# Three half tiles behind the full ones in a routed expert network, and ScalarE's logarithm of a layer norm straight from the variance

## The chip, the cores and the metric

The kernel runs on one core of one Trainium2 chip (trn2). The metric is the device time of one execution in microseconds. TensorE does the matrix products, VectorE and ScalarE the elementwise work and the reductions, GpSimd (POOL in the profile) small vector work and the indirect DMAs, and SyncE issues most other DMAs. The engines run their own instruction streams and wait for each other by semaphores.

## The reference, cut to what matters

The input is 8 sequences of 512 tokens with 256 features. The first layer is attention with 16 heads of 16 features and a gated memory; its output is added to the input and normalised. The second is a network of four experts with 1,024 hidden units, of which every token uses two.

```python
x = layernorm(x + attention(x))            # (x - mean) / sqrt(var + 1e-5), over 256 features
logits = x @ wr + br                       # 4 experts
topk_vals, topk_idx = top_k(logits, 2)
gates = softmax(topk_vals)
h = gelu(x @ w1[e] + b1[e])                # for every expert e
y = h @ w2[e] + b2[e]
c = (gelu(b1) @ w2 + b2); c_sum = c.sum(0)
ffn = sum_k gates[k] * (y[topk_idx[k]] - c[topk_idx[k]] + c_sum)
out = layernorm(x + ffn)
```

## The kernel before, in words

**Attention.** A step of the attention (`step`, run by `schedule`) handles three sequences at once: it prepares the queries and the row maxima of one, does scores and values of the one before, and output projection, first layer norm and routing of the one before that. The list `stages_of_a_step` sets the order in which each engine runs the stages, by hand; each engine keeps that order strictly. There are nine such steps (0 to 8); what then remains of the last sequence is spread over the expert network (`stages_of_the_tail`).

The first layer norm has the stages `layernorm` 0 to 3 on VectorE and `seed` on ScalarE. Part 0 takes statistics of four blocks (L1832) and joins them (L1836). Part 1 adds 1e-5 to the four variances (L1841). ScalarE takes the logarithm and the exponential of -0.5 times it (L1066, L1068), a first value of 1/sqrt(var + 1e-5). Parts 2 and 3 refine it by one Newton step (L1844 to L1852). Between them VectorE finds row maxima of scores (`late_maxima`, `maxima`; L1926) in banks that TensorE fills (L1366), and TensorE turns them into rows (L1381); it splits the next queries (L1637).

**Experts.** After routing, each token's row is written into its two experts' regions of `slots` by indirect DMAs (`scatter`, L844). The experts' rows are then worked off in tiles of 256 rows. There are at most 8192 / 256 + 3 = 35 tiles, since each of the four experts may leave a part tile; a table gives every tile its expert, the row from which it starts, and how many of its first rows another tile has done already. The table's first 25 entries are made early, the last 12 after the last batch is routed (`late_table`, parts 0 to 4, in steps 18 to 20).

A step `t` of `ffn_schedule` runs the first layer of tile t (`first_layer`, L1518: 8 hidden blocks, each 6 float16 products of 256 columns, since weights and rows are split in a high and a low part) and, block by block between them, the second layer of tile t-1 (`second_layer`, L1531: also 6 products of 256 columns a block). After the fourth block TensorE transposes the rows of tile t+1 (`rows_of`, L1262), which SyncE has loaded (`load_rows`, L654) once VectorE has finished the gates of tile t-1 (`row_gates`, L2073 to L2085). ScalarE takes two Gelus a block (L1181, L1185), VectorE their difference (L2098). The output rows are scaled (L2129, L2135) and added to `sums` in memory by GpSimd's indirect DMAs (L950). Steps 0 to 22 are written out, 23 to 32 are a loop, 33, 34 and the closing step 35 are written out.

**The end.** The last two tiles are "kept": they are not added in memory. A matrix that tells which of their rows belong to the same token (`same`, L2090) sums them on TensorE (`kept_sums`, L1507), while their tokens' rows of `sums`, as they are after tile 32, are gathered (L986). SyncE loads all of `sums` when the adds up to tile 32 have landed; statistics (L2154), scaling and stores (L762) follow. Last, GpSimd stores the four kept blocks by indirect DMAs over the rows that they replace (L997), waits for them and ends with a DRAIN (L178).

Of the kernel before, what the change touches and what calls it, by code (L numbers as in the profile page):

```python
# [10 lines left out]
ALU = mybir.AluOpType  # L11
AX = mybir.AxisListType

P = 128
# [24 lines left out]
UNROLLED = EARLY - 2  # L39
# [4 lines left out]
KEPT = 2  # L44
FIRST_KEPT = TILES - KEPT
KEPT_BLOCKS = KEPT * ROWS // P
# [38 lines left out]
def stages_of_the_tail():  # L85
# [22 lines left out]
        (19, 0): [("late_table", 1)], (19, 1): [("late_table", 2)], (20, 0): [("late_table", 3)], (20, 1): [("late_table", 4)],  # L108
    }
# [65 lines left out]
def attention_and_ffn(nc, x_tok, x_tr, w_proj, qk_bias, v_bias, mem_bias, gate_bias, mem_scale, iter_mix, decay_logits, w_out,  # L175
                      out_bias, w_route, b_route, w_1, b_1, w_2, b_2, out):
    ctx = ExitStack()
    with ctx:  # L178
# [91 lines left out]
        token_kept, at = carve(arena_b, at, (KEPT, ROWS // P), I32)  # L270
        again, at = carve(arena_b, at, (ROWS // P,), F32)
        first_seen, at = carve(arena_b, at, (KEPT, ROWS // P), F32)
        from_place, at = carve(arena_b, at, (KEPT, ROWS // P), F32)
        place_kept, at = carve(arena_b, at, (KEPT, ROWS // P), F32)
        token_out, at = carve(arena_b, at, (KEPT, ROWS // P), I32)
# [7 lines left out]
        same, at = carve(arena_a, 4 * E * CHUNKS * CHUNK, (KEPT_BLOCKS, KEPT * ROWS), F32)  # L283
# [97 lines left out]
        mean_var = sb("mean_var", [P, C, 2], F32)  # L381
        rs = sb("rs", [P, 4, C], F32)
# [116 lines left out]
        def ffn_schedule(eng, tile, before_late):  # L499
# [28 lines left out]
        assert UNROLLED % 2 and not (FIRST_KEPT - UNROLLED) % 2 and KEPT == 2  # L528
# [19 lines left out]


# [6 lines left out]
        def _(sp):  # L556
# [95 lines left out]
            def load_rows(t, par):  # L652
                first = sp.value_load(tab_i[0:1, 1, bass.ds(value(t), 1)], min_val=0, max_val=E * REGION - ROWS)
                sp.dma_start(rows_x[par], slots[bass.ds(first, ROWS), :].rearrange("(r p) d -> p r d", p=P)).then_inc(rows_x_in[par], 16)  # L654
# [70 lines left out]
            def tile(t, par, up, down):  # L725

                if up:
# [5 lines left out]
                    if not kept(t):  # L733
# [29 lines left out]
            sp.wait_ge(out_s, 16 * len(UNITS_STORED))  # L763


        @block.gpsimd
        def _(pool):
# [45 lines left out]
            def later_constants():  # L813
# [11 lines left out]
                pool.wait_ge(route_set, 15)  # L825
# [137 lines left out]
            def places_of_kept_rows():  # L963

                pool.wait_ge(same_done, KEPT_BLOCKS + 1)
                pool.tensor_scalar(place_kept[:, :, :], lane[:, :].rearrange("p (k m) -> p k m", k=KEPT), float(N), None, ALU.add).then_inc(kept_chain, 1)
                pool.tensor_scalar(again[:, :], again[:, :], -1.0, 1.0, ALU.mult, ALU.add).then_inc(kept_chain, 1)
                for k in range(KEPT):
                    x = rows_x[(FIRST_KEPT + k) % 2]
# [1290 lines left out]
```

## Time and profile before

| | |
|---|---|
| median of 3 runs | 1076.24 us (1074.39 to 1084.21) |
| the profiled execution | 1078.08 us, span 1076.4 us |
| granted TensorE clock, mean | 0.953 |
| TensorE busy | 948.3 us (88%), 8038 products |
| VectorE busy | 737.6 us (69%) |
| ScalarE busy | 602.9 us (56%) |
| GpSimd busy | 443.4 us (41%) |

A busy time is a share of a span with very different stages. The attention runs to some 620 us, the expert network to 1036 us, then comes the second layer norm with no products. A timeline row gives the start of a group of instructions and its length; in square brackets stands the idle time ahead of it and who ended it. Products are pipelined, so that the distance of two starts, not the length of one, tells what a product costs. The profiled execution is slower by 1.84 us than the median.

### The profile page before, as it was taken

Reading aid. Unit: us, or ns where it says so; the run is one execution under the profiler, and the core shown is the slowest. Engines: PE = TensorE matmul, PEld = TensorE weight load, DVE = VectorE, ACT = ScalarE, POOL = GpSimd, SP = SyncE. Lnnn points to the kernel's source line nnn. Section 1 sums busy time; section 2 is a strip of 40 time slices with the busy share of each in tenths; the row PEclk is TensorE's granted clock in tenths of the full one; section 3 lists DMA queues with packets and bytes.
Section 4 is the critical chain, followed back from the end, with each engine's and each line's share of the span. In section 5 each row is a group of like instructions: output and inputs, shape, how many; then the busy total and the mean of one; then the engine's idle time right before and its main releaser. Section 6 shows DMA issues by size and latency. Waiting matters only on the chain. (4 is left out here: it accounts for less than half of the span.)

```text
span 1076.4 us, 26814 instructions
## 1 busy us (share of the span) xinstructions
PE 948.3 (88%) x8038; PEld 688.6 (64%) x8039; DVE 737.6 (69%) x2668; ACT 602.9 (56%) x1358; POOL 443.4 (41%) x398
## 2 busy tenths in 40 slices
PE   3698998996998997989879889999989989999970
PEld 1244656554655564565545668888879869989860
DVE  4637797794896885978968658876545655555563
ACT  4155563552563554545535668776676656666653
POOL 6437064273353552654544633332322433223243
PEclk9789999899999998999989989999999989999995
DMA  4784103223114033032030453232323322323264
GB/s 144 243 215 141 31 22 127 53 62 129 33 60 120 22 100 80 2 124 56 21 134 7 138 187 83 48 51 47 50 46 60 71 51 52 49 49 49 41 203 159
DMA packets 60852, 90.38 MB, mean 84 GB/s; under 512 B 8700, under 2 KB 50192, under 8 KB 59696
## 3 DMA queue, kind: packets, MB, share of 16 engines
q1 hardware_dynamic: 45336, 62.20, 19.8%
q0 software_dynamic: 14112, 22.42, 10.8%
q10 hardware_dynamic: 1280, 4.19, 1.1%
q8 instruction: 67, 1.10, 0.4%
q14 instruction: 57, 0.47, 0.1%
HBM read 52.79 MB, written 35.86 MB: 82 GB/s over the span
## 5 line engine op out<-in xcount | busy, mean ns | idle before, releaser
L1926 DVE CUSTOM_DVE_ANT_0 junk<-sm,mask_ts 128x512 bf16<-128x512 f32 (+3 forms) x512 | 220.3, 486 | 60.0 <-PE sm L1366 57.7
L1110 ACT ACTIVATE arena_b<-st 128x512 f32<-128x512 f32 x320 | 180.7, 598 | 139.2 <-PE st L1328 95.1
L950 POOL DMA_INDIRECT sums<-arena_b x66 | 110.1, 1667 | 275.0 <-DVE arena_b L2135 264.7
L2098 DVE TENSOR_TENSOR arena_b<-arena_b 128x256 f16<-128x256 f32 x280 | 116.3, 427 | 110.6 <-ACT arena_b L1185 106.7
L1326 PE MATMUL st<-arena_a 128*128 128x384 f16 (+3 forms) x512 | 129.8, 310 | 28.7 <-issue 18.6
L1366 PE MATMUL sm<-arena_a 128*128 128x512 f16 (+3 forms) x512 | 113.7, 311 | 13.7 <-DVE maxes L1926 6.6
L1518 PE MATMUL sm<-arena_b,arena_a 128*128 128x256 f16 x840 | 115.8, 274 | 3.5 <-issue 3.3
L1518 PE MATMUL st<-arena_b,arena_a 128*128 128x256 f16 x840 | 116.2, 276 | 1.7 <-ACT arena_b L1185 1.6
L1531 PE MATMUL pv<-arena_a,arena_b 128*128 x864 | 116.7, 273 | 0.0
L1531 PE MATMUL sm<-arena_a,arena_b 128*128 x816 | 112.6, 274 | 2.5 <-issue 2.4
L1346 PE MATMUL pv<-arena_b 128*32 128x512 f32 (+3 forms) x1024 | 96.9, 470 | 10.5 <-ACT arena_b L1110 8.4
L1326 PEld LDWEIGHTS st<-arena_a 128*128 128x128 f16 x512 | 51.1, 100 | 85.0 <-issue 40.0
L1181 ACT ACTIVATE arena_b<-sm,arena_b 128x256 f32<-128x256 f32 x140 | 66.8, 477 | 67.9 <-PE sm L1518 49.7
L1181 ACT ACTIVATE arena_b<-st,arena_b 128x256 f32<-128x256 f32 x140 | 66.7, 476 | 61.1 <-PE st L1518 41.6
L844 POOL DMA_INDIRECT slots<-res,slot_i x64 | 62.8, 981 | 89.7 <-DVE slot_i L1915 72.3
L1328 PE MATMUL st<-mask_st,ident_b 128*128 128x128 bf16 x512 | 97.4, 224 | 0.0
L1518 PEld LDWEIGHTS sm<-arena_b,arena_a 128*128 x840 | 82.5, 98 | 14.5 <-issue 4.4
L1518 PEld LDWEIGHTS st<-arena_b,arena_a 128*128 x840 | 82.5, 99 | 13.3 <-issue 3.3
L1531 PEld LDWEIGHTS pv<-arena_a,arena_b 128*128 128x128 f16 x864 | 84.4, 98 | 9.9
L1531 PEld LDWEIGHTS sm<-arena_a,arena_b 128*128 128x128 f16 x816 | 80.1, 98 | 13.1 <-issue 3.5
L1366 PEld LDWEIGHTS sm<-arena_a 128*128 128x128 f16 x512 | 41.7, 99 | 59.3 <-DVE maxes L1926 30.0
L1284 PE MATMUL ms<-arena_b 128*128 128x208 f16 (+2 forms) x576 | 70.8, 275 | 3.4 <-DVE zs L2008 3.1
(335 smaller groups left out, 1752.2 us busy)
## 6 DMA issues: line engine op xcount, KB each, us to landing
arena_b<-slots SPq DMA_DIRECT2D x35, 260.0 KB
arena_a<-w SPq DMA_DIRECT2D x8, 1024.0 KB, 5.9
arena_b<-x_tr SPq DMA_DIRECT2D x8, 512.0 KB, 4.4
q_rows<-arena_b SPq DMA_DIRECT2D x32, 128.0 KB
k_rows<-arena_b SPq DMA_DIRECT2D x32, 128.0 KB
arena_a<-q_rows SPq DMA_DIRECT2D x32, 128.0 KB
arena_a<-k_rows SPq DMA_DIRECT2D x32, 128.0 KB
res<-x_tok POOLq DMA_DIRECT2D x8, 512.0 KB, 6.8
```

What stands on the lines that cost most here:

```text
L950: pool.indirect_dma_start(sums, bass.IndirectOffsetOnAxis(ap=token_now[:, 1 - par, m:m + 1], axis=0), y_out[1 - par][:, m, :], None, compu ...
L1110: act.activation(probs[:, q, :], st_ps[piece % 2][:, :], ACT.Exp, scale=SCORE_SCALE).then_inc(exp_done, 1)
L1181: act.activation(g_32[:, hc % 4, :], u_bank(hc)[:, 0:ROWS], ACT.Gelu, bias=b1_now[:, par, hc:hc + 1], scale=1.0 / W_SCALE).then_inc(gelu_d ...
L1284: last = pe.matmul(out, xs[b_par][:, kc, shift:shift + P], ws[:, kc, cols:cols + n_cols], start=start and kc == 0 and n == 0, stop=kc == K ...
L1326: pe.matmul(out[:, at:at + width], ks[:, h % 2, h // 2, s * P:(s + 1) * P], qs[:, h // 2, s * P:T], start=m == 0, stop=False, skip_group_c ...
L1328: last = pe.matmul(out[:, at:at + P], ident_b[:, :], mask_st[:, :], start=False, stop=True, skip_group_check=True)
L1346: last = pe.matmul(out[32 * hl:32 * hl + 32, s * P:T], v_aug[:, s, 4 * g + hl, :], probs[:, slot, col:col + width], start=cls == 0, stop=c ...
L1366: last = pe.matmul(sm_ps[n % 3][:, at:at + width], qs[:, j, tile * P:(tile + 1) * P], ks[:, p, j, 0:width], start=m == 0, stop=True, skip_ ...
L1518: last = pe.matmul(u_bank(hc)[:, 0:ROWS], w_by_expert[:, up_expert, at:at + P], xs[par][:, kc, :], start=kc == 0 and n == 0, stop=kc == KC ...
L1531: last = pe.matmul(y_ps[1 - par][:, m * D:(m + 1) * D], gs[1 - par][:, hc, m * P:(m + 1) * P], w_by_expert[:, down_expert, at + lo * CHUNK ...
L1926: last = dve.tensor_tensor_reduce(junk[:, n % 3, at:at + width], sm_ps[n % 3][:, at:at + width], mask_ts[:, T - width:T], 1.0, NEG, ALU.ad ...
L2098: dve.tensor_tensor(g_lo[par][:, hc, :], g_32[:, hc % 4, :], g_hi[par][:, hc, :], ALU.subtract).then_inc(hid_done, 1)
```

## The change

Tiles 32, 33 and 34 become half tiles of 128 rows; full are 0 to 31. Counted in halves of 128 rows, the experts need at most 8192 / 128 + 3 = 67 of them, which is 2 x 32 + 3; each expert has full tiles and at most one half tile. Where the halves are too many or too few for three, a full tile is cut in two, and the table says so. All three half tiles are kept. The adds in memory end with tile 31. The late table becomes longer, gets a sixth part in step 21, and the written out steps end with 21. The first layer norm loses L1841, and ScalarE's logarithm reads the variance with a bias of 1e-5. SyncE takes over GpSimd's last wait.

```diff
-UNROLLED = EARLY - 2
+UNROLLED = EARLY - 3
+HALVES = E - 1
+LATE_FULL = TILES - HALVES - EARLY
-KEPT = 2
-FIRST_KEPT = TILES - KEPT
-KEPT_BLOCKS = KEPT * ROWS // P
+FIRST_KEPT = TILES - HALVES
+KEPT_BLOCKS = HALVES
+KEPT_ROWS = KEPT_BLOCKS * P
...
+        (21, 0): [("late_table", 5)],
...
-            with eng.Fori(0, (FIRST_KEPT - UNROLLED) // 2) as k:
+            with eng.Fori(0, (FIRST_KEPT - 2 - UNROLLED) // 2) as k:
...
-            for t in range(FIRST_KEPT, TILES):
+            for t in range(FIRST_KEPT - 2, TILES):
...
+        def rows_in_tile(t):
+            return P if kept(t) else ROWS
+        def row_blocks(t):
+            return (slot_of(t),) if kept(t) else (0, 1)
...
-                sp.dma_start(rows_x[par], slots[bass.ds(first, ROWS), :].rearrange("(r p) d -> p r d", p=P)).then_inc(rows_x_in[par], 16)
+                to = rows_x[par] if rows == ROWS else rows_x[par][:, slot_of(t):slot_of(t) + 1, :]
+                sp.dma_start(to, slots[bass.ds(first, rows), :].rearrange("(r p) d -> p r d", p=P)).then_inc(rows_x_in[par], 16)
...
             sp.wait_ge(out_s, 16 * len(UNITS_STORED))
+            sp.wait_ge(kept_moved, 32 * KEPT_BLOCKS)
...
+                pool.memset(eps[:, :], LN_EPS).then_inc(route_set, 1)
-                pool.wait_ge(route_set, 15)
+                pool.wait_ge(route_set, 16)
...
             for n in range(KEPT_BLOCKS):
-                pool.indirect_dma_start(out, bass.IndirectOffsetOnAxis(ap=token_out[:, n // 2, n % 2:n % 2 + 1], axis=0), rows_kept[:, n, 0:D], None).then_inc(kept_moved, 16)
-            pool.wait_ge(kept_moved, 32 * KEPT_BLOCKS)
+                pool.indirect_dma_start(out, bass.IndirectOffsetOnAxis(ap=token_out[:, n:n + 1], axis=0), rows_kept[:, n, 0:D], None).then_inc(kept_moved, 16)
...
                 def seed(_):
-                    act.wait_ge(var_done, n_of(i - 1))
-                    act.activation(rs[:, 2, :], rs[:, 0, :], ACT.Ln).then_inc(seed_log, 1)
+                    act.wait_ge(var_done, n_of(4 * (i - 1)))
+                    act.activation(rs[:, 2, :], mean_var[:, :, 1], ACT.Ln, bias=eps[:, 0:1]).then_inc(seed_log, 1)
...
-                        act.activation(g_32[:, hc % 4, :], u_bank(hc)[:, 0:ROWS], ACT.Gelu, bias=b1_now[:, par, hc:hc + 1],
+                        act.activation(g_32[:, hc % 4, 0:rows], u_bank(hc)[:, 0:rows], ACT.Gelu, bias=b1_now[:, par, hc:hc + 1],
...
-                            last = pe.matmul(u_bank(hc)[:, 0:ROWS], w_by_expert[:, up_expert, at:at + P], xs[par][:, kc, :],
+                            last = pe.matmul(u_bank(hc)[:, 0:rows_in_tile(t)], w_by_expert[:, up_expert, at:at + P], xs[par][:, kc, 0:rows_in_tile(t)],
...
-                    for m in range(2):
+                    for m in range(len(row_blocks(t - 1))):
                         for n, (gs, lo) in enumerate(((g_hi, 0), (g_hi, 1), (g_lo, 0))):
...
-                            t_chain(dve.bn_aggr(mean_var[:, n, :], bst[:, n, :]))
+                            dve.bn_aggr(mean_var[:, n, :], bst[:, n, :]).then_inc(var_done, 1)
...
-                        t_wait()
-                        dve.tensor_scalar(var, mean_var[:, :, 1], LN_EPS, None, ALU.add).then_inc(var_done, 1)
...
-                        t_chain(dve.tensor_tensor(u, y, y, ALU.mult))
+                        t_chain(dve.scalar_tensor_tensor(u, y, -0.5, y, ALU.mult, ALU.mult))
                         t_wait()
-                        t_chain(dve.scalar_tensor_tensor(h, u, -0.5, var, ALU.mult, ALU.mult))
+                        t_chain(dve.scalar_tensor_tensor(h, mean_var[:, :, 1], LN_EPS, u, ALU.add, ALU.mult))
...
-                for k in range(KEPT):
-                    rows = rows_kept[:, 2 * k:2 * k + 2, 0:D]
-                    dve.tensor_tensor(rows, st_ps[k][:, :].rearrange("p (m d) -> p m d", d=D), rows, ALU.add).then_inc(kept_sum, 1)
+                for k in range(2):
+                    m = min(2, KEPT_BLOCKS - 2 * k)
+                    rows = rows_kept[:, 2 * k:2 * k + m, 0:D]
+                    dve.tensor_tensor(rows, st_ps[k][:, 0:m * D].rearrange("p (m d) -> p m d", d=D), rows, ALU.add).then_inc(kept_sum, 1)
```

The same narrowing to the rows of a tile is made at the conversions of the rows, the gates, the differences and the scaling of the outputs. The late table's parts 0 to 4 are written anew (42 instructions of VectorE before, 69 now, with part 5): they count full and half tiles apart.

VectorE in a step of the attention, at the end of the layer norm's statistics; `sm` are the banks of scores and `maxes` the maxima. Before:

```order
L1836 BN_AGGR mean_var<-bst 128x2
L165 REGISTER_ALU
L1841 TENSOR_SCALAR rs<-mean_var 128x4
L165 REGISTER_ALU
L1926 ISA junk,maxes<-sm,mask_ts 128x512
L1926 ISA maxes 128x1
```

The same place now:

```order
L1916 BN_AGGR mean_var<-bst 128x2
L168 REGISTER_ALU
L2005 ISA junk,maxes<-sm,mask_ts 128x512
L2005 ISA maxes 128x1
L168 REGISTER_ALU
L2005 ISA junk,maxes<-sm,mask_ts 128x384
```

L1841 is gone, and the maxima follow the last join.

TensorE in step 34 before: one block of tile 34's first layer (L1518) and of tile 33's second (L1531).

```order
L1518 ISA
L1518 MATMUL st<-arena_b,arena_a 128x256 x2
L1518 ISA
L1518 MATMUL st<-arena_b,arena_a 128x256
L1518 ISA
L1518 MATMUL st<-arena_b,arena_a 128x256 x2
L1518 ISA
L1518 MATMUL st<-arena_b,arena_a 128x256
L1531 ISA
L1531 MATMUL sm<-arena_a,arena_b 128x256
L1531 ISA
L1531 MATMUL sm<-arena_a,arena_b 128x256 x5
```

One such block of step 34 now, where both tiles are halves:

```order
L1554 ISA
L1554 MATMUL st<-arena_b,arena_a 128x128 x2
L1554 ISA
L1554 MATMUL st<-arena_b,arena_a 128x128
L1554 ISA
L1554 MATMUL st<-arena_b,arena_a 128x128 x2
L1554 ISA
L1554 MATMUL st<-arena_b,arena_a 128x128
L1567 ISA
L1567 MATMUL pv<-arena_a,arena_b 128x256
L1567 ISA
L1567 MATMUL pv<-arena_a,arena_b 128x256 x2
```

The first layer keeps its six products with 128 columns each, the second has three products of 256 columns in place of six.

GpSimd behind the loop, where the adds of the last added tiles (L950, now L988) and the gathers of the kept rows (L986, now L1022) stand. Before, then now:

```order
L504 COMPARE_AND_BRANCH
L950 DMA sums<-arena_b 4352x256 x2
L986 DMA res<-sums,arena_b 128x256 x4
L966 TENSOR_SCALAR arena_b<-lane 128x4
L967 TENSOR_SCALAR arena_b<-arena_b 128x2
```

```order
L516 COMPARE_AND_BRANCH
L988 DMA sums<-arena_b 4352x256 x6
L1022 DMA res<-sums,arena_b 128x256 x3
L1004 TENSOR_SCALAR arena_b<-lane 128x3
L1005 TENSOR_SCALAR arena_b<-arena_b 128x2
```

Behind the loop stand the adds of three tiles (29 to 31) in place of one (32), and three gathers in place of four.

## Rows read from the trace of the kernel before

**Rows 1.** Busy time by stage (stretch, length, five engines, PEclk, DMA, GB/s).

```profile
870.00:1008.00 138.00, 138.00 (x1256) 124.01 (x1255) 81.15 (x268) 91.06 (x217) 38.41 (x24) 0.99 0.29 47
```

**Rows 2.** Timeline of TensorE, steps 31 and 32 (start, us, instructions).

```profile
991.24 0.60 PE L1262 MATMUL ms<-ident,arena_b 128*128 128x128 f32 x4
...
996.92 0.82 PE L1518 MATMUL st<-arena_b,arena_a 128*128 128x256 f16 x6
...
1002.16 0.60 PE L1262 MATMUL ms<-ident,arena_b 128*128 128x128 f32 x4
```

**Rows 3.** Chain of work that ended last (start, us, what).

```profile
1023.90 3.63 DMA sums<-arena_b
...
1052.27 1.31 DVE arena_b L2154 x4
1054.23 1.29 DVE res L2143 x2
```

**Rows 4.** Timelines of VectorE, GpSimd and TensorE, 216 to 236 us [idle before <-releaser].

```profile
221.04 1.39 DVE L1841 TENSOR_SCALAR rs<-mean_var 128x4 f32<-128x4 f32 x1
222.34 0.68 DVE L1926 CUSTOM_DVE_ANT_0 junk<-sm,mask_ts 128x512 bf16<-128x512 f32 x1
...
220.60 1.81 POOL L891 TENSOR_TENSOR lines<-t 128x768 f32<-128x768 f32 x1
...
223.09 0.39 PE L1366 MATMUL sm<-arena_a 128*128 128x256 f16 x2 [0.53 <-DVE maxes L1926]
...
225.81 0.39 PE L1381 MATMUL sm<-ident,maxes 128*16 128x128 f32 x2 [0.71 <-DVE maxes L1926]
```

**Rows 5.** Line L1841 (duration ns min/median/max), and TensorE's timeline at 518 us.

```profile
L1841 DVE TENSOR_SCALAR rs<-mean_var x8: 164/1374/1407, 146.9 to 774.9; 128x4 f32<-128x4 f32 x8
...
518.90 0.28 PE L1381 MATMUL sm<-ident,maxes 128*16 128x128 f32 x1 [1.20 <-DVE maxes L1926]
```

**Rows 6.** Timeline of TensorE in the attention, 542 us.

```profile
542.65 0.22 PE L1328 MATMUL st<-mask_st,ident_b 128*128 128x128 bf16 x1
542.70 0.22 PE L1326 MATMUL st<-arena_a 128*128 128x128 f16 x1
542.76 0.22 PE L1328 MATMUL st<-mask_st,ident_b 128*128 128x128 bf16 x1
```

**Rows 7.** Groups of instructions by form, weight loads (busy, mean ns).

```profile
L1518 PEld LDWEIGHTS sm<-arena_b,arena_a 128*128 x840 | 82.5, 98 | 14.5 <-issue 4.4
```

**Rows 8.** Timelines of VectorE, SyncE's queue and TensorE, 1008 to 1014 us.

```profile
1008.22 0.16 DVE L2085 TENSOR_TENSOR arena_b<-arena_b 128x2 f32<-128x2 f32 x1
...
1009.21 0.38 SPq L654 DMA_DIRECT2D arena_b<-slots  x1
...
1013.25 0.66 PE L1262 MATMUL ms<-ident,arena_b 128*128 128x128 f32 x4
```

**Rows 9.** Timeline of TensorE, the kept sums.

```profile
1040.23 3.72 PE L1507 MATMUL st<-arena_b,arena_a 128*128 128x256 f32 x16 [0.78 <-DVE arena_b L2135]
```

**Rows 10.** Timeline of GpSimd, the last gathered store.

```profile
1067.92 0.96 POOL L997 DMA_INDIRECT out<-res,arena_b  x1 [0.31 <-issue]
```

**Rows 11.** The program's end, L178 (duration ns min/median/max, first and last start).

```profile
L178 POOLq DRAIN  x1: 5661/5661/5661, 1070.5 to 1070.5; - x1
```

**Rows 12.** Timelines of VectorE and TensorE around the late table, 871 to 883 us.

```profile
871.67 0.17 DVE L1787 TENSOR_TENSOR arena_b<-arena_b 128x12 f32<-128x12 f32 x1
...
873.29 0.17 DVE L1796 TENSOR_TENSOR tab_f<-arena_b 128x12 f32<-128x12 f32 x1
...
876.83 0.82 PE L1518 MATMUL st<-arena_b,arena_a 128*128 128x256 f16 x6
...
882.56 0.43 DVE L2098 TENSOR_TENSOR arena_b<-arena_b 128x256 f16<-128x256 f32 x1 [0.54 <-ACT arena_b L1185]
```

**Rows 13.** Timeline of TensorE in step 20.

```profile
859.61 0.27 PE L1531 MATMUL sm<-arena_a,arena_b 128*128 x1
...
868.85 1.01 PE L1531 MATMUL sm<-arena_a,arena_b 128*128 x4
```

More of the change, by code:

```diff
@@ L732, in tile @@
                         sp.wait_ge(table_done, 6)
-                    if not kept(t):
+                    if not isinstance(t, int) or t + 2 < TILES:
                         load_rows(t + 2, par)
@@ L1761, in late_table @@
                 at, n = EARLY, LATE
-                tiles, change, tau_n = n_tiles[:, :], more[:, 0:E - 1], tau[:, 0:n]
+                place, fulls, change, flags = tile_no[:, 0:n], n_tiles[:, :], more[:, 0:E - 1], past[:, :, 0:n]
                 if part == 0:
@@ L1776, in late_table @@
+                    f(dve.memset(starts_odd[:, 0:1], 0.0))
+                    f(dve.tensor_copy(starts_odd[:, 1:2], odd[:, 0:1]))
                     f_wait()
-                    f(dve.tensor_scalar(tau_n, tile_no[:, 0:n], last_tile[:, :], None, ALU.min))
+                    for e in range(1, E):
+                        f(dve.tensor_tensor(starts_odd[:, e + 1:e + 2], starts_odd[:, e:e + 1], odd[:, e:e + 1], ALU.add))
+                        f_wait()
+                    f(dve.scalar_tensor_tensor(full_end[:, 0:1], starts[:, E:E + 1], float(LATE_FULL + 1), starts[:, E:E + 1], ALU.is_ge, ALU.add))
@@ new lines, in late_table @@
+                    for e in range(E - 1):
+                        f(dve.scalar_tensor_tensor(flags[:, e], full_no, starts[:, e + 1:e + 2], is_full, ALU.is_ge, ALU.mult))
+                    f_wait()
+                    for e in range(E - 1):
+                        f(dve.scalar_tensor_tensor(flags[:, e], half_no, starts_odd[:, e + 1:e + 2], flags[:, e], ALU.is_ge, ALU.add))
+                    f(dve.tensor_scalar(over[:, 0:n], half_no, starts_odd[:, E:E + 1], float(ROWS), ALU.is_ge, ALU.mult))
@@ new lines, in late_table @@
+                    f_wait()
+                    f(dve.tensor_tensor(tab_f[:, 3, at:at + n], flags[:, 0], flags[:, 1], ALU.add))
+                    f_wait()
+                    f(dve.tensor_tensor(tab_f[:, 3, at:at + n], tab_f[:, 3, at:at + n], flags[:, 2], ALU.add))
+                    f_wait()
+                elif part == 3:
+                    f(dve.tensor_tensor(change, starts[:, 2:E + 1], starts[:, 1:E], ALU.subtract))
+                    f_wait()
+                    by_position(in_expert[:, 0:n], n, starts[:, 1:2], change)
+                    f(dve.tensor_tensor(full_no, full_no, in_expert[:, 0:n], ALU.subtract))
+                    f(dve.tensor_tensor(early, early, fulls, ALU.add))
+                    f_wait()
+                    f(dve.tensor_tensor(full_no, full_no, is_full, ALU.mult))
@@ L1781, in late_table @@
                     f(dve.tensor_tensor(change, early[:, 1:E], early[:, 0:E - 1], ALU.subtract))
                     f_wait()
-                    f(dve.tensor_tensor(change, change, tiles[:, 0:E - 1], ALU.subtract))
+                    by_position(in_expert[:, 0:n], n, early[:, 0:1], change)
+                    f(dve.tensor_tensor(in_expert[:, 0:n], in_expert[:, 0:n], full_no, ALU.add))
+                    f(dve.scalar_tensor_tensor(part_of, place, float(LATE_FULL + 1), is_full, ALU.is_ge, ALU.mult))
```

186 lines of the change are left out of this document (112 added, 74 removed).

## The prediction, made before the changed kernel had run

> **What bounds the kernel now.** I read the busy time by stage first, then the chain that ended last, then single stretches of the engines. In the steady part of the expert network TensorE is busy for all of its 138 us, at a granted clock of 0.99; VectorE has 81 and ScalarE 91 [rows 1]. One full tile of 256 rows is one step of 10.92 us, from the transposes (L1262) of one to those of the next. From 996.92 to 1002.16 it runs 48 products of 256 columns, 0.109 us each; a step has 96 of them, 10.48 us, and the four transposes make up the other 0.44 [rows 2]. So there the work that TensorE is given sets the time.
>
> The chain's last 52 us run outside TensorE [rows 3]. The last add to `sums` (L950) is issued at 1023.90, it lands 3.63 us later, and only then the blocks are loaded. Then come statistics, scaling, the stores and four gathered stores (L997), the last at 1067.92 [rows 10]. Everything ahead of 1023.90 that TensorE does moves this tail; what it does behind is hidden. The last add belongs to tile 32, and it goes out when TensorE has ended the step of tile 33.
>
> In the attention steps the reader should look at one place. `L1841`, four numbers a partition, lasts 1.39 us, from 221.04 on, and the maxima behind it start at 222.34. GpSimd's L891 runs from 220.60 to 222.41. TensorE waits for the maxima twice, 0.53 and 0.71 us [rows 4]. L1841 runs 8 times, with a median of 1.374 us and a least one of 0.164 [rows 5]; it is long at five of them, each time with two such waits on TensorE.
>
> **The first layer norm.** The change drops L1841. ScalarE takes ln(variance + eps) from `mean_var` by itself, with one small activation as before, and VectorE's two later small instructions stay two. VectorE so gains 222.34 - 221.04 = 1.30 us at each of the five places, and 0.1 at the others. Not all of it reaches TensorE. The maxima that are ready are done earlier, but the split of the queries (L1637, behind them in VectorE's order) waits for ScalarE, so of 1.24 us of waits I take 1.0. It ought to last until the step's end, since the maxima, their rows and the next step's scores hang on each other. 5 x 1.0 = **5.0 us**; the ends are 0, if another wait takes its place, and 5 x 1.30 = 6.5.
>
> **The tiles.** Before, 34 first layers and 33 second layers precede the last add. Now it belongs to tile 31 and follows 32 full first layers, one half one and 32 second layers. That is a full step less: 10.92. The half first layer has 48 products of 128 columns in place of 256. The nearest row is the attention's: products of 128 columns, each with its own weights, start at 542.65, 542.70 and 542.76, 0.055 us apart [rows 6], half of 0.109. So it saves 48 x (0.109 - 0.055) = 2.6, and two transposes fewer save 0.2. Together 13.7. Against it stands the weight load, 98 ns a piece [rows 7]; were it the pace, the half layer would save 48 x (0.109 - 0.098) = 0.5 only, and the term would be 11.6. I take 0.055, as those rows have such loads too.
>
> The Trainium skill, "TensorE: Matmul & The Clock Gate", section "Back-to-back issue gap", speaks against the 0.055: it gives about 81 ns for a load and a product of 128 columns in a sustained stream. By it the half layer would save 1.3 and the sum come out 1.3 us later.
>
> A shorter step meets the row loads. In the step of tile 32, which begins at 996.92 [rows 2], VectorE ends the gates at 1008.38, SyncE issues the load of tile 34 at 1009.21 and TensorE's transposes wait for it until 1013.25 [rows 8], 16.33 after the step's beginning. Now the load of tile 33 is due 10.92 + 4 x (0.33 + 0.66) = 14.9 us after the beginning of step 31. With a landing as late as before TensorE would wait 1.4 us; with half of the rows it can be near 0. No row has a load of 128 rows; I take 0.8. The term is 13.7 - 0.8 = **12.9 us**, between 10 and 13.7.
>
> **Behind the last add** TensorE has two steps of half by half, 8 x (0.33 + 0.33) = 5.3 us each, where the load of tile 34 may cost 2 more, then 24 products (2.6) and 9 float32 products (before: 8 in 3.7 us, [rows 9]), some 4.1. The kept sums ended at 1043.95 and were read at 1054.23 [rows 3, 9], a cover of 10.3 us; the new sequence is some 2 us shorter than the old one, so the cover stays. Were it gone, every microsecond above it would be added.
>
> **The kept blocks, now three.** VectorE adds 256 columns less (half of one of two, 1.29 / 4 = 0.3) and takes three statistics for four (1.31 / 4 = 0.3) ahead of the last scaling [rows 3]: **0.6 us**. One gathered store less: 0.96 us and the 0.31 ahead of it, **1.3 us** [rows 10]. GpSimd no longer waits for their landing; SyncE does. GpSimd's closing DRAIN began at 1070.5, behind the landing, and still took 5.66 us [rows 11], so it does not wait for data. Starting it with the last store's issue, at about 1068.9, brings up to 1.5; the other end is 0, if it then waits for the landing. I take **1.4**.
>
> **The late table** has 69 VectorE instructions for 42, in six places for five. Nine of them (L1787 to L1796) ran from 871.67 to 873.46, 0.20 each [rows 12], so it costs 5.4 us of VectorE, at most 3.0 at one place. ScalarE may run four blocks (5.2 us) ahead of VectorE, and nothing on TensorE waits sooner: nothing. But the last part now lies in step 21 and TensorE waits for it ahead of step 22. That step's products began at 876.83 before, and VectorE ended its fourth subtraction, behind which the part now stands, at 882.99 [rows 12], 6.2 us into it; with 1.4 for the part it ends 3.3 us ahead of the step's end. That is the cover; what goes beyond it would be TensorE's. One more memset and the constant of a wait, early and beside loads, are nothing.
>
> **The sum.** 5.0 + 12.9 + 0.6 + 1.3 + 1.4 = 21.2 us. The profiled execution took 1078.08 (span 1076.40), so 1056.9. It lies 1.8 above the median of the three runs, 1076.24, which is within their spread of 10 us; I keep **1057**.
>
> **Rivals.**
> - *The layer norm gives nothing* (0.18). The waits on the maxima go to another term: ScalarE and the trip of the rows of maxima through memory close the step too. For it: in a step where L1841 took 0.17, TensorE waited for the maxima 1.20 us as well [rows 5]. Against it: the maxima follow L1841 without idle time on VectorE [rows 4], so there VectorE sets the pace. Time 1056.9 + 5.0 = 1062.
> - *The weight loads pace the half tile* (0.10), by the row of 98 ns. Time 1056.9 + 2.1 = 1059. The skill's 81 ns, named above, would give 1058.
> - *The stall in step 20 moves* (0.09). From 859.61 to 868.85 TensorE starts 12 products with waits on nothing that the profile shows [rows 13], while GpSimd issues the eight scatters of the last batch. 9.2 - 1.3 = 7.9 us. The change alters VectorE's code around it, not TensorE's, so I expect it again. Gone, it would give 1049.
> - *A new wait* (0.10): the table in step 22, or landings later than reckoned in the step of tile 32, 5 to 10 us in all. Time 1062 to 1067.
> - *Slower* (0.03). The code behind the loop grows from two full tiles and the closing one to two full, three half and the closing one. If instructions arrive there as late as at 859.61, each such stall costs 7.9 us; from the third on, 23.7 against 21.2, the kernel is slower: 1080.
>
> The forecast itself has 0.50.
>
> **Range and chances.** The forecast's own bounds are 1054.5 (the high ends add 1.5 + 0.8 + 0.1) and 1061 (the low ends of the tiles and of the DRAIN take 2.7 + 1.4). Taking in the first three rivals and most of the fourth, the range is 1049 to 1066; some 0.15 is left out, the fastest of the third rival among it. Within 1% of 1076.24 begins at 1065.5; 1% is what a measurement of this kernel can tell from no change. Faster by over 1%: 0.87; within 1%: 0.10; slower by over 1%: 0.03.
>
> **What the profile of the changed kernel would show.** At the layer norm the maxima start right behind the aggregates, and TensorE's two waits fall below 0.2 us; if each attention step is still as long, the first rival holds. The step of tile 32 lasts 8.1 to 9.5 us, those of 33 and 34 about 5.5 to 8, and products of 128 columns start 0.055 apart; at 0.08 or 0.1 the loads pace them. The last add is issued 17 to 18 us earlier than 1023.90. The tail from its landing to the last statistics is unchanged, and GpSimd's DRAIN starts within 0.3 us of its last store and lasts 5.7. A second stall like that of 859.61, a wait of TensorE ahead of step 22, or kept sums that end behind the last blocks' statistics would make the prediction wrong.

## The result and the profile of the changed kernel

The changed kernel takes **1068.08 us** in the median of 12 runs (1059.31 to 1071.6), the one before 1078.13 (12 runs beside it): a ratio of 0.9893, with a 95% interval of 0.9862 to 0.9924. That is 11.5 us faster (8.2 to 14.9), where the prediction had 21.2. 1068.08 lies 2 us above the predicted range. One execution of it, 1080.95 us at a lower granted clock (0.934), counts as slow and is left out, and all ratios are of fast executions alone. The profiled execution took 1065.71 us; its page begins:

```profile
span 1064.0 us, 26504 instructions
PE 930.5 (87%) x7944; PEld 669.6 (63%) x7945; DVE 728.3 (68%) x2679; ACT 596.8 (56%) x1357; POOL 444.2 (42%) x397
```

TensorE is busy for 18 us less than before (948.3), with 94 products fewer in the records; the time fell by 11.5. The question is where the rest of the forecast went.

**The layer norm's place** is a timeline of VectorE in the changed kernel, in the step that [rows 4] show; L1912 is now the statistics, L1916 the aggregates, L2005 the maxima, L1673 the split of the queries.

```profile
219.98 1.40 DVE L1912 BATCH_NORM_STATS2 bst<-res 128x6 f32<-128x256 f32 x4
221.29 0.37 DVE L1916 BATCH_NORM_AGGREGATE mean_var<-bst 128x2 f32<-128x6 f32 x4
221.69 0.69 DVE L2005 CUSTOM_DVE_ANT_0 junk<-sm,mask_ts 128x512 bf16<-128x512 f32 x1
```

The maxima start behind the aggregates, with nothing between them. On TensorE, in its timeline of the same stretch, the two waits of 0.53 and 0.71 us have become one:

```profile
225.35 0.39 PE L1418 MATMUL sm<-ident,maxes 128*16 128x128 f32 x2 [0.29 <-DVE maxes L2005]
```

That is 0.95 us less, where 1.0 was forecast. But the expert network, whose first transposes started at 617.22, starts at 616.66 in this profile, only 0.56 us earlier.

**The half tiles** in a timeline of TensorE: L1554 is the first layer, L1567 the second, L1299 the transposes.

```profile
999.84 0.50 PE L1554 MATMUL st<-arena_b,arena_a 128*128 128x128 f16 x6
1000.17 0.82 PE L1567 MATMUL sm<-arena_a,arena_b 128*128 x6
...
1004.19 0.44 PE L1299 MATMUL ms<-ident,arena_b 128*128 128x128 f32 x2 [0.23 <-DMA arena_b<-slots]
...
1012.17 0.44 PE L1299 MATMUL ms<-ident,arena_b 128*128 128x128 f32 x2 [0.56 <-DMA arena_b<-slots]
```

Six products of 128 columns take 1000.17 - 999.84 = 0.33 us, 0.055 each, half of the 0.66 of before. The rows of tiles 33 and 34 are waited for by 0.23 and 0.56 us.

**Behind the last add** [rows 3] had 3.72 us from its issue (1023.90) to the loads of `sums` (1027.62). The changed kernel's rows are from the timelines of GpSimd, VectorE and SyncE (L988 is the add, L1022 the gathers, L2165 the last instruction of the gates of tile 34, L791 the loads):

```profile
1013.25 1.56 POOL L988 DMA_INDIRECT sums<-arena_b  x1 [0.31 <-issue]
1019.16 1.03 POOL L1022 DMA_INDIRECT res<-sums,arena_b  x1 [4.36 <-DVE arena_b L2153]
...
1019.58 0.16 DVE L2165 TENSOR_TENSOR arena_b<-arena_b 128x1 f32<-128x1 f32 x1
...
1019.94 0.50 SPq L791 DMA_DIRECT2D outer<-sums  x1
```

Now it is 6.69 us. With a landing as quick as before the add would be in memory by some 1017 (an estimate from [rows 3]), but SyncE works in its program's order. In its steps for tiles 33 and 34 it waits for the transposes and the gates of that tile (`xt_ready`, `row_info`), although it loads no rows there any more. The gates of tile 34 end at 1019.74, 0.2 us ahead of the loads. The last instruction of the same gates in the kernel before, from the timeline of VectorE:

```profile
1023.55 0.16 DVE L2085 TENSOR_TENSOR arena_b<-arena_b 128x2 f32<-128x2 f32 x1
```

There they ended at 1023.71, 0.2 us ahead of the issue of the last add (1023.90) and 3.9 us ahead of the loads, so that SyncE's wait was over while the add was still under way. Now the last add is that of tile 31, one step earlier in the order, and the gates of tile 34 end 6.5 us behind its issue.

**The closing DRAIN** [rows 11], and the last gathered store of the changed kernel:

```profile
1057.48 0.96 POOL L1033 DMA_INDIRECT out<-res,arena_b  x1 [0.30 <-issue]
...
L181 POOLq DRAIN  x1: 8315/8315/8315, 1055.5 to 1055.5; - x1
```

It starts between the gathered stores, at 1055.5, and lasts 8.3 us. From the last store's issue to the end of the span it is 6.57 us, where it was 8.48.

### The profile page after: what moved, and what is told of

The parts are those of the page before. It is cut to its first block and busy times, and to the rows that moved or that the text cites. A ratio compares the mean times of both kernels' runs of the same rounds, so it can differ in the third digit from the quotient of the medians.

```text
span 1064.0 us, 26504 instructions
## 1 busy us (share of the span) xinstructions
PE 930.5 (87%) x7944; PEld 669.6 (63%) x7945; DVE 728.3 (68%) x2679; ACT 596.8 (56%) x1357; POOL 444.2 (42%) x397
## 3 DMA queue, kind: packets, MB, share of 16 engines
q0 software_dynamic: 13728, 21.90, 10.6%
## 5 line engine op out<-in xcount | busy, mean ns | idle before, releaser
L2005 DVE CUSTOM_DVE_ANT_0 junk<-sm,mask_ts 128x512 bf16<-128x512 f32 (+3 forms) x512 | 220.5, 487 | 60.1 <-PE sm L1403 57.6
L988 POOL DMA_INDIRECT sums<-arena_b x64 | 112.3, 1755 | 262.7 <-DVE arena_b L2217 252.7
L2179 DVE TENSOR_TENSOR arena_b<-arena_b 128x256 f16<-128x256 f32 (+1 forms) x280 | 112.7, 416 | 104.5 <-ACT arena_b L1222 98.1
L1554 PE MATMUL sm<-arena_b,arena_a 128*128 128x256 f16 (+1 forms) x840 | 111.7, 269 | 4.3 <-issue 4.3
L1554 PE MATMUL st<-arena_b,arena_a 128*128 128x256 f16 (+1 forms) x840 | 112.7, 271 | 2.1 <-ACT arena_b L1222 1.6
L1567 PE MATMUL pv<-arena_a,arena_b 128*128 x816 | 112.3, 273 | 0.6 <-DVE arena_b L2179 0.6
L1567 PE MATMUL sm<-arena_a,arena_b 128*128 x792 | 110.1, 274 | 2.0 <-issue 1.9
L1218 ACT ACTIVATE arena_b<-st,arena_b 128x256 f32<-128x256 f32 (+1 forms) x140 | 65.4, 467 | 66.2 <-PE st L1554 42.9
L1218 ACT ACTIVATE arena_b<-sm,arena_b 128x256 f32<-128x256 f32 (+1 forms) x140 | 65.5, 468 | 63.6 <-PE sm L1554 47.4
L1554 PEld LDWEIGHTS sm<-arena_b,arena_a 128*128 x840 | 80.5, 98 | 16.0 <-issue 6.6
L1554 PEld LDWEIGHTS st<-arena_b,arena_a 128*128 x840 | 80.3, 99 | 13.8 <-issue 4.2
L1567 PEld LDWEIGHTS pv<-arena_a,arena_b 128*128 128x128 f16 x816 | 78.8, 98 | 11.2 <-issue 1.6
L1567 PEld LDWEIGHTS sm<-arena_a,arena_b 128*128 128x128 f16 x792 | 76.7, 98 | 11.2 <-issue 1.9
```

What stands on the lines that cost most here:

```text
L988: pool.indirect_dma_start(sums, bass.IndirectOffsetOnAxis(ap=token_now[:, 1 - par, m:m + 1], axis=0), y_out[1 - par][:, m, :], None, compu ...
L1218: act.activation(g_32[:, hc % 4, 0:rows], u_bank(hc)[:, 0:rows], ACT.Gelu, bias=b1_now[:, par, hc:hc + 1], scale=1.0 / W_SCALE).then_inc(g ...
L1554: last = pe.matmul(u_bank(hc)[:, 0:rows_in_tile(t)], w_by_expert[:, up_expert, at:at + P], xs[par][:, kc, 0:rows_in_tile(t)], start=kc == ...
L1567: last = pe.matmul(y_ps[1 - par][:, m * D:(m + 1) * D], gs[1 - par][:, hc, m * P:(m + 1) * P], w_by_expert[:, down_expert, at + lo * CHUNK ...
L2005: last = dve.tensor_tensor_reduce(junk[:, n % 3, at:at + width], sm_ps[n % 3][:, at:at + width], mask_ts[:, T - width:T], 1.0, NEG, ALU.ad ...
L2179: dve.tensor_tensor(g_lo[par][:, hc, 0:rows], g_32[:, hc % 4, 0:rows], g_hi[par][:, hc, 0:rows], ALU.subtract).then_inc(hid_done, 1)
```

## The experiments

Each kernel ran beside the kernel before on the same chip. Differences in microseconds are the ratio less one, times some 1080 us of the kernel before.

### The two halves of the change

`ln_only` is the kernel before with the changed layer norm, `tiles_only` the changed kernel with the old one.

```diff
-                    act.activation(rs[:, 2, :], rs[:, 0, :], ACT.Ln).then_inc(seed_log, 1)
+                    act.activation(rs[:, 2, :], mean_var[:, :, 1], ACT.Ln, bias=eps[:, 0:1]).then_inc(seed_log, 1)
...
-                        dve.tensor_scalar(var, mean_var[:, :, 1], LN_EPS, None, ALU.add).then_inc(var_done, 1)
```

> The kernel before with the change's layer norm alone. Theory (the gain is given back: in the changed kernel the way from the statistics to the rows of the maxima got 1.1 us shorter in five steps, and yet the expert network began only 0.56 us earlier, since the steps' ends wait for trips through memory): 0 to 1 us faster than before. Rival (the 5.0 us of the prediction are there, and the profile of the changed kernel lost them to some chance of its run): 4 to 5 us faster.

> The changed kernel with the layer norm of before, so that only the tiles, the late table and the end are changed. Theory (nearly all of the gain is here): 10 to 11.5 us faster than before, at most 1 us slower than the changed kernel. Rival (the layer norm is worth 5): only 6 to 7 us faster than before.

`ln_only`: ratio 1.0002 (0.9978 to 1.0026), so nothing. `tiles_only`: 0.9886 (0.9846 to 0.9927), 12.3 us faster, a little more than the 10 to 11.5 expected. Within the noise the first theory's numbers hold, its reason did not, as the next part shows: in `ln_only` as in the changed kernel something happens in the expert network, where the layer norm has no part.

### The add that is blocked

The step times of tiles 5 to 7 (from one start of the transposes to the next) add up to 35.04 us in the kernel before, to 38.42 in the changed one and to 38.68 in `ln_only`. What differs comes first where VectorE begins step 4 and GpSimd adds tile 2 to `sums`. Timelines of the kernel before, of GpSimd (L950) and VectorE (L2135 the scaling of tile 2's outputs, L2098 the subtractions of tile 4, L1631 the splits of expert weights):

```profile
672.31 0.61 DVE L2135 TENSOR_SCALAR arena_b<-arena_b 128x256 f32<-128x256 f32 x2
...
672.89 1.51 DVE L2098 TENSOR_TENSOR arena_b<-arena_b 128x256 f16<-128x256 f32 x4
...
672.93 1.55 POOL L950 DMA_INDIRECT sums<-arena_b  x1 [5.98 <-DVE arena_b L2135]
...
674.32 2.35 DVE L1631 SCALAR_TENSOR_TENSOR arena_a<-arena_a 128x1024 f16<-128x1024 f32 x2
...
674.79 2.17 POOL L950 DMA_INDIRECT sums<-arena_b  x1 [0.30 <-issue]
```

The same of the changed kernel (L988, L2217, L2179, L1667), with the gates' first instruction (L2157) and the transposes of tile 6 (L1299) behind:

```profile
671.35 0.61 DVE L2217 TENSOR_SCALAR arena_b<-arena_b 128x256 f32<-128x256 f32 x2
...
671.87 1.43 DVE L2179 TENSOR_TENSOR arena_b<-arena_b 128x256 f16<-128x256 f32 x4
...
671.97 5.36 POOL L988 DMA_INDIRECT sums<-arena_b  x1 [6.06 <-DVE arena_b L2217]
...
673.21 2.36 DVE L1667 SCALAR_TENSOR_TENSOR arena_a<-arena_a 128x1024 f16<-128x1024 f32 x2
...
677.63 1.55 POOL L988 DMA_INDIRECT sums<-arena_b  x1 [0.30 <-issue]
...
681.53 0.17 DVE L2157 CAST arena_b<-arena_b 128x2 int32<-128x2 f32 x1 [3.18 <-DMA sums<-arena_b]
...
685.94 0.66 PE L1299 MATMUL ms<-ident,arena_b 128*128 128x128 f32 x4 [1.79 <-DMA arena_b<-slots]
```

Before, GpSimd's add starts 0.04 us behind VectorE's first subtraction and takes 1.55 us. Now it starts 0.10 us behind it and takes 5.36, and ends 1.76 us behind VectorE's run of four subtractions and two splits (675.57), not far from the 1.55 us of an add that is not held up: it seems to stand until that run is over. It is VectorE that has moved. Counted from the start of the scaling, the add starts at 0.62 us in both kernels, the first subtraction at 0.58 before and at 0.52 now. So it is in all 18 traces: 0.58 with the short add, 0.52 with the long one. The second add starts 3.8 us later than it did, VectorE waits 3.18 us for its landing before the gates, SyncE loads the rows of tile 6 after them, and TensorE waits 1.79 us. The Trainium skill, "SBUF — State Buffer", section "SBUF: two separate sides", states that VectorE and GpSimd share a port pair as an exclusive lock, and that a DMA issued by GpSimd cannot get its descriptors written while VectorE runs an instruction in a two-port mode. The rows agree that VectorE can hold up such a DMA, 5.36 against 1.55 us. By its section "Who interferes with whom" the lock is held for one instruction, and a `tensor_tensor` was not seen to stall the DMA. The rows differ from that: the add stood through a run of six, four of them TENSOR_TENSOR. That this port is what held it is therefore not shown, only that VectorE's run does.

The old layer norm had the short add in all of its traces, the new one the long add in all of its own. The first experiment on it shortened VectorE's run in step 4 (`before_w`, `ln_only_w`, `after_w`):

```diff
-        (4, 0): [("weights", 12), ("weights", 13)], (4, 1): [("weights", 14)],
+        (4, 0): [("weights", 12)], (4, 1): [("weights", 13), ("weights", 14)],
```

> The kernel before, with one of the two expert weight splits (1.2 us each on VectorE) that stand in the first half of step 4 moved to the second. In all four traces with the old layer norm GpSimd's first add of step 4 starts just ahead of VectorE's four subtractions and takes 1.55 us; so there is nothing to win here. Theory: an add of 1.55 us again, the steps of tiles 5 to 7 take 34.5 to 35.7 us, the same time as before within 0.5 us. Rival (the place of the weights matters by itself): 1 us or more slower or faster.

> The kernel with the new layer norm alone, and the same weight split moved. In all six traces with the new layer norm that add takes 5.36 us (and the next 3.89), as it starts just behind VectorE's first subtraction and stands until VectorE's run of subtractions and splits has a gap; the adds land later, so do gates and rows, and the steps of tiles 5 to 7 take 38.4 to 39.1 us. Theory (the layer norm gained some 3.5 us in the attention and these steps gave them back): with the shorter run on VectorE the add takes at most 3.5 us, the three steps at most 36.5, and the kernel is 2 to 4 us faster than ln_only, so 2 to 4 us faster than before. Rival (the layer norm gained nothing in the attention, and the two step times are chance): as ln_only, within 1 us of before.

> The changed kernel with the same weight split moved. Theory: the three steps at most 36.5 us instead of 38.4 to 39.1, the kernel 2 to 3.5 us faster than the changed one, 13 to 15 us faster than before. Rival (TensorE meets the next late transfer instead, or the shorter wait is lost to a fall of its clock): less than 1 us faster than the changed one.

`before_w`: add 1.55 us, the three steps 36.02, ratio 1.0004 (0.9974 to 1.0033). `ln_only_w`: the add fell to 3.88 us, by about one split, but the next tile's rose to 4.22, the three steps stayed at 38.75, and the ratio is 1.0004 (0.9980 to 1.0029): the theory's 2 to 4 us did not come. `after_w`: 3.88, 38.74 and 0.9868 (0.9825 to 0.9911), 14.2 us faster; it can't be told from the changed kernel, and since its three steps did not get shorter, that its time lies in the forecast 13 to 15 is luck. The edit only moved the collision one step on.

The second changes nothing but the place of the code. Without L1841 VectorE's program has 1717 instructions ahead of the scaling in step 4 (semaphore instructions not counted), with it 1724: L1841 stands there five times, with two register instructions. The add in question is one tile ahead of that scaling; the difference of seven is the same there. So seven small memsets were put between the attention and the expert network (`ln_pad7`, `after_pad7`), and nine into the kernel before (1733, 16 more than 1717: `before_pad9`).

```diff
             schedule(dve, step)
+            for n in range(7):
+                dve.memset(pad[:, n:n + 1], 0.0)
```

> The kernel with the new layer norm alone, and seven small memsets that lead nowhere on VectorE between the attention and the expert network. The new layer norm has seven VectorE instructions less ahead of step 4 in the program (1717 for 1724); with these it has as many again. Seven traces with 1717 have a first add of 5.36 or 3.88 us in step 4, five with 1724 have 1.55. Theory (the place of VectorE's code decides by a tenth of a microsecond who is first there, GpSimd's add or VectorE's subtraction): the add takes 1.55 us again, the steps of tiles 5 to 7 take 34.5 to 36 us instead of 38.4, and the kernel is 2 to 4 us faster than before, which is then the layer norm's gain in the attention. Rival (the place doesn't matter, the new layer norm works in another way): 3.8 to 5.4 us for the add, the same time as before within 1 us.

> The kernel before with nine such memsets at the same place, 16 instructions away from where the code of step 4 lies with the new layer norm alone. Theory of the place, if it counts in blocks of 16: the add takes 5.36 us here as well, the steps of tiles 5 to 7 take 38.4 to 39.1 us, and the kernel is 3 to 4 us slower than before. Rival (the old layer norm keeps the add short whatever the place): 1.55 us, the same time as before within 0.7 us.

> The changed kernel with the same seven memsets. Theory: add of 1.55 us, three steps of 34.5 to 36 us, 2.5 to 3.5 us faster than the changed kernel, so 13 to 15.5 us faster than before. Rival: as the changed kernel, 10.5 to 12.5 us faster than before.

The same adds in the timelines of GpSimd, first `ln_pad7`, then `before_pad9` with TensorE's transposes of tile 6:

```profile
665.10 1.55 POOL L953 DMA_INDIRECT sums<-arena_b  x1 [6.07 <-DVE arena_b L2139]
666.96 2.17 POOL L953 DMA_INDIRECT sums<-arena_b  x1 [0.30 <-issue]
```

```profile
670.63 5.36 POOL L951 DMA_INDIRECT sums<-arena_b  x1 [6.06 <-DVE arena_b L2138]
676.29 1.55 POOL L951 DMA_INDIRECT sums<-arena_b  x1 [0.30 <-issue]
...
684.81 0.66 PE L1263 MATMUL ms<-ident,arena_b 128*128 128x128 f32 x4 [2.14 <-DMA arena_b<-slots]
```

The adds and the steps came as the theory had them, on both sides. `ln_pad7`: short add, three steps 34.73 us, ratio 0.9974 (0.9950 to 0.9997), 2.8 us faster than before. `before_pad9`: long add, 38.57 us, 1.0029 (1.0002 to 1.0056), 3.1 us slower, by nine memsets of no use. `after_pad7`: short, 34.94, 0.9861 (0.9828 to 0.9894), 15.0 us faster, which can't be told from the changed kernel. Over 17 traces (that of `before_table`, with a lower clock through the attention, is left out) the three steps are 34.4 to 36.0 us in the seven with the short add and 38.4 to 39.1 in the ten with the long one (5.36 us, or 3.88 with the moved split). The loss stays: from the first transposes of the expert network to those of tile 32 it is 373.8 us in the mean of the seven and 377.5 in that of the ten, as much as the three steps differ. With the same add the new layer norm is worth 2.8 us in one pair (`ln_pad7` against before) and 2.9 in the other (`ln_only` against `before_pad9`).

### The loads behind the last add

`sp_free`: SyncE waits for a tile's transposes and gates only where it then loads rows. `early_34` besides loads the rows of tile 34 with those of tile 32 and takes its gates earlier.

```diff
-                    sp.wait_ge(xt_ready, n_of(t + 1))
-                    sp.wait_ge(row_info, n_of(t + 1))
+                    if not isinstance(t, int) or t + 2 < TILES:
+                        sp.wait_ge(xt_ready, n_of(t + 1))
+                        sp.wait_ge(row_info, n_of(t + 1))
```

> The changed kernel, but SyncE waits for a tile's transposes and gates only where it then loads rows, so not in the steps of tiles 33 and 34. Theory (in the changed kernel the loads of the sums wait for the gates of tile 34, 6.69 us behind the last add's issue, where it had been 3.72): the loads are issued 3.6 to 3.9 us behind the last add, and the kernel is 2.5 to 3.0 us faster than the changed one. Rival (something behind them, the gathers of the kept tokens or the vector engines that are still busy with the last half tiles, is then what the end waits for): the loads are early, but the time falls by less than 1 us.

> The changed kernel with SyncE's waits left out as in sp_free, and besides the rows of tile 34 loaded together with those of tile 32 (they have the other half of its buffer) and its gates taken behind those of tile 33. Theory (the wait of TensorE for these rows, 0.45 to 0.83 us, lies behind the last add and is covered, so that only the loads of the sums matter): 2.5 to 3.5 us faster than the changed kernel, within 1 us of sp_free. Rival (the earlier gathers and gates let the end begin earlier still): 4 us or more faster than the changed kernel.

The chain of waits of `sp_free` (the last add lands, L789 is SyncE's wait for it, L792 the first load):

```profile
1016.08 3.69 DMA sums<-arena_b
...
1019.78 0.03 SPq L789
...
1019.85 0.39 SPq L792
...
1020.29 11.71 DMA o_t<-sums
```

The loads go out 3.77 us behind the last add, in `early_34` 3.94, where the six traces with half tiles and SyncE's old waits have 6.57 to 9.30 (9.30 in `after_pad7`, where TensorE waited 1.90 us for the rows of tile 34 and its gates came later still). From the transposes of tile 32 to the end it is 67.97 and 67.18 us, against 69.67 in the changed kernel; part of the 3 us is lost again, since the load of `o_t` takes 11.71 us instead of 10.49. Ratios: `sp_free` 0.9871 (0.9827 to 0.9915), 13.9 us faster than before; `early_34` 0.9858 (0.9810 to 0.9906), 15.3. Their intervals overlap with the changed kernel's, so by these runs alone only the wait is shown, not the time. The same edit with one of the two on the add:

> The changed kernel with both: the weight split moved, and SyncE's waits left out as in sp_free. Theory (both gains are on the path and add up): 15.5 to 18 us faster than before, faster than every kernel here. Rival (they do not add up): within 1 us of after_w.

> The changed kernel with SyncE's waits left out as in sp_free, and the seven memsets. Theory: 2 to 3 us faster than after_pad7 and, with both, 16 to 19 us faster than before. Rival (the two gains don't add up): within 1 us of after_pad7.

`sp_free_pad7`: 1059.05 us against 1078.73, ratio 0.9825 (0.9795 to 0.9856), 18.9 us faster, and 3.9 more than `after_pad7`, whose interval it still touches; the changed kernel's (0.9862 to 0.9924) it does not. `sp_free_w`: 1057.98 against 1077.56, ratio 0.9805 (0.9766 to 0.9844), 21 us faster, though its three steps take 38.63 us; it is the fastest measured, and can't be told from `sp_free_pad7`. Both beat the kernel before and the changed one. In each of the two pairs, which ran on one chip in one session, the kernel without the waits has the lower median by 5.2 us; of 36 comparisons of single executions it loses 1 (`sp_free_w` against `after_w`) and 4 (`sp_free_pad7` against `after_pad7`). So the waits cost time; the loads had been late by 2.7 us in the first pair and 5.4 in the second. That `sp_free_w` beats its forecast of 15.5 to 18 us with the long add still in it is not explained. What the short add is worth in whole time beside a free SyncE stays open: `sp_free_pad7` is 5 us faster than `sp_free`, with intervals that overlap, and not faster than `sp_free_w`.

### The DRAIN, the table, the written out tiles

`pool_waits` gives GpSimd its own last wait again:

```diff
-            sp.wait_ge(kept_moved, 32 * KEPT_BLOCKS)
...
+            pool.wait_ge(kept_moved, 32 * KEPT_BLOCKS)
```

> The changed kernel, but GpSimd waits for the landing of its gathered stores itself, as before, and not SyncE. Theory (the prediction's term: the closing DRAIN of 5.7 us or more starts earlier by the landing when GpSimd does not wait): 1.4 us slower than the changed kernel. Rival (the DRAIN, 8.3 us in the changed kernel's profile and 5.7 in that of before, takes as much longer as it starts earlier): no difference, within 0.5 us, and a DRAIN of 5.7 us again.

```profile
1061.50 0.96 POOL L1032 DMA_INDIRECT out<-res,arena_b  x1 [0.30 <-issue]
...
L181 POOLq DRAIN  x1: 5334/5334/5334, 1064.1 to 1064.1; - x1
```

From the last store's issue to the end it is 8.15 us here, with the moved wait 6.57 in nine of nine traces: 1.6 us. In the whole time (0.9913, 0.9883 to 0.9942, 9.4 us faster than before) it lies the right way, inside the noise. The rival was right that the DRAIN gets longer, by 3.0 us, but it starts 4.6 us earlier against the last store (2.0 ahead of it instead of 2.6 behind), and the rest is gained.

> The changed kernel as it is, once more, to have it beside the three others. From the transposes of tile 32 to the end the changed kernel is 15.5 us shorter than the kernel before, and the whole only 11: the medians of all kernels so far leave 993 to 996 us ahead of those transposes without the half tiles and 998 to 999 with them. Theory (the loss ahead of tile 32 is real): 10.5 to 12.5 us faster than before, and again 3 us or more less than its stage behind tile 32 gives. Rival (chance of the runs): 14 to 16 us faster.

`after_again` is the changed kernel once more: 0.9871 (0.9819 to 0.9922), 13.9 us faster. It settles nothing between its two theories.

> The kernel before, with the loop of the tiles ending two tiles earlier and tiles 31 and 32 written out, as in the changed kernel. Theory (the longer code behind the loop costs the 3 us that are missing ahead of tile 32): 2 to 4 us slower than before. Rival (code that is not yet reached costs nothing): the same within 1 us.

> The kernel before, with 27 more small VectorE instructions that lead nowhere in the late table, and its last part in step 21, so as many instructions in the same places as in the changed kernel. Theory (the longer table costs part of the missing 3 us, in steps 18 to 24): 1 to 3 us slower than before. Rival (the prediction's zero): the same within 0.7 us.

`before_written` (the loop ends at tile 30) has 1.0010 (0.9982 to 1.0039): longer code behind the loop costs nothing that shows. `before_table` (27 idle instructions in the table's places) has 1.0021 (0.9989 to 1.0054): 2.3 us slower, between -1.2 and 5.8, so it stays open. The traces say a little more: tiles 20 to 23 take 52.68 us in the mean of the seven with the old table (51.75 to 53.73) and 53.84 in the ten with the new (52.75 to 54.63). That is 1.2 us in the mean, but 1.0 of it lies between the transposes of tiles 20 and 21, where the stall of [rows 13] is (18.07 and 19.04 us), and 0.2 in the other three. So the stretch is slower with the new table, and that the table is the cause is not shown.

## Why the prediction was wrong

| term | forecast, us | measured, us | from |
|---|---|---|---|
| layer norm, in the attention | 5.0 | 2.8 | `ln_pad7` against before |
| place of VectorE's code | none | -3.0 | `ln_only` less `ln_pad7` |
| late table and its stretch | 0 | -1.2 | tiles 20 to 23, means of the traces |
| tile 32 to the last add | 12.9 | 13.2 | 32.27 to 19.08, means |
| last add to the loads | 0 | -3.4 | 3.92 to 7.29, means |
| loads to the end | 3.3 | 4.1 | 48.77 to 44.64, means |
| sum | 21.2 | 12.5 | the whole: 11.5 (8.2 to 14.9) |

(The means are over seven traces without half tiles and six with them and the old waits of SyncE, the last of these without `pool_waits`.)

**The tiles were right.** The last add came 13.2 us earlier after tile 32's transposes, where 12.9 were forecast, and products of 128 columns started 0.055 us apart. The rival of the weight loads (98 ns) is out. The Trainium skill, "TensorE: Matmul & The Clock Gate", section "Back-to-back issue gap", gives 81 ns for such a pair; the rows of 0.33 us for six products differ, and they decide. The wait for rows ahead of the last add was 0.23 us where 0.8 were taken.

The last add itself was issued only 10.7 us earlier (1013.25 for 1023.90), not 17 to 18, since in this trace the transposes of tile 32 began 3.1 us later than before (994.38 for 991.24). Those 3.1 us belong to the terms that follow.

**The layer norm's step failed in two ways.** The place was right: TensorE's waits for the maxima in the whole attention fall from 15.1 us in the mean of five traces with the old layer norm (14.0 to 17.1) to 10.6 in twelve with the new (9.5 to 11.1), 4.5 us for the 5.0 forecast. But 5 x 1.0 took for granted that each step keeps it to its end. The whole time gives 2.8, with an interval of 0.3 to 5.4 that still holds 5.0; the expert network starts 3.0 us earlier in the mean of the same traces (616.6 for 619.6, and single ones spread from 610 to 626). So the term was probably too large, and by how much is not settled; that the steps also end on a trip through memory is argued only. Then seven instructions less move all code of VectorE behind them, and the prediction had no term for that. In the expert network it costs 3.6 us by the traces, 3.0 by the times. The rival "the layer norm gives nothing" had the time of `ln_only` right and the reason wrong, and its 1062 for the changed kernel was 6 us too low.

**The sentence that failed at the end** is that only the landing of the last add holds the loads [rows 3]. For the kernel before it was true, by 3.9 us. The change pulls the last add ahead by a step, and what stood ahead of the loads in SyncE's order, done in time before, was now last: 2.7 to 5.4 us later than the landing allows. The prediction named a new wait as a rival, at other places (step 22, rows of tile 33), and counted for SyncE only the waits that the change adds, not those that it passes. They stand in SyncE's `tile`, a few lines above the loads.

**The late table** was taken as nothing with a cover of 3.3 us at step 22. No such wait ahead of step 22 came; the 1.2 us lie almost all in the step of tile 20, and their cause stays open.

**Smaller terms.** The gathered store: 3.95 us from the first to the last before, 2.71 now, 1.24 of 1.3. The DRAIN: 1.6 to 1.9 of 1.4, just above its end of 1.5, but not as forecast: it started 2.0 us ahead of the last store and lasted 8.3 us, not 5.7. The stall of step 20 is there again (19.50 us for that tile, 19.42 before), so the rival that it goes is out, and a third such stall behind the loop did not come. The kept sums ended at 1034.5, ahead of their reading at 1045.00.

## What to carry to other kernels

When a change pulls the event that starts the tail earlier, list everything that stands ahead of the tail on its queue, and give each its time: what was done in time may now be last. A change of a few instructions on one engine can shift a race somewhere else, so measure it also with the instructions padded back; a gain of 3 us and a loss of 3 us look like no effect. Here GpSimd's add got through quickly or stood for a whole run of VectorE's work by 0.06 us at its start, and a shorter run only shortened the wait.

## What the runs showed of the hardware

An indirect add of GpSimd that starts 0.10 us behind the first of six VectorE instructions in a row took 5.36 us, one that starts 0.04 us behind it 1.55. With one split less in the row it took 3.88. Which of the two happens went with the place of VectorE's code in all 18 traces: 1717 and 1733 instructions ahead gave the long add, 1724 the short one. One kernel alone, the changed one, was traced twice, with the same outcome. That the places 16 apart agree was forecast from a guess on blocks of 16, and one pair does not prove the block. GpSimd's closing DRAIN was longer where it started ahead of the last store (8.31 us for 5.33), and still the end came 1.6 us sooner.
